# Looks and guards spread over the units, first half's output statistics on ScalarE, and six of the compares on GpSimd

**Trace summary.** The page is one execution under the profiler, slowest core; times in us unless marked ns, Lnnn a source line. Parts: engine busy times, 40 slices in busy tenths (PEclk is TensorE's granted clock), DMA queues, the critical chain, the costliest instruction groups (busy, mean ns, idle before and its releaser), DMA issues.

```text
span 228.8 us, 8579 instructions; the slowest of 8 cores (227.5 to 228.8 us)
## 1 busy us (share of the span) xinstructions
PE 177.3 (78%) x3866; PEld 170.0 (74%) x3866; DVE 185.5 (81%) x379; ACT 185.0 (81%) x175; POOL 143.1 (63%) x114
## 2 busy tenths in 40 slices
PE   8999798765817997988699999799789949991000
PEld 8787586765817987987599999799789949990000
DVE  2033869996799899999999899989979897999930
ACT  2639999999999999981999999999999997043050
POOL 1130019899898998999999999946301940499100
PEclk9997999999795999999889999999979997997555
DMA  6999998560696565859000110000000000004141
GB/s 177 287 124 77 80 87 80 167 203 4 97 79 53 52 52 44 77 98 281 16 3 3 66 34 3 3 6 3 3 3 3 6 1 3 6 3 134 49 142 55
DMA packets 7962, 15.22 MB, mean 67 GB/s; under 512 B 624, under 2 KB 5488, under 8 KB 7920
## 3 DMA queue, kind: packets, MB, share of 16 engines
q0 software_dynamic: 1152, 4.19, 23.0%
q1 hardware_dynamic: 6624, 10.16, 15.3%
q10 hardware_dynamic: 144, 0.26, 0.5%
HBM read 25.04 MB, written 2.16 MB: 119 GB/s over the span
## 4 chain that ended last, share of the span: by engine, by line
ACT 55%; DVE 26%; PE 11%; issue 5%; DVEq 0%; ACTq 0%
ACT Us L417 54%; DVE Lm L647 5%; DVE Gm L646 5%; PE acc L470 3%; DVE seen L653 3%; PE acc L571 2%; PE acc L486 2%; DVE st L710 1%; PE acc L578 1%; PE acc L580 1%; DVE hx L678 1%; DVE acc L665 1%; DVE acc L675 1%; DVE acc L673 1%; DVE st L696 1%
## 5 line engine op out<-in xcount | busy, mean ns | idle before, releaser
L417 ACT ACTIVATE Us<-sB,dpos 128x1024 fp8e4<-128x1024 f32 x128 | 167.8, 1457 | 9.5 <-DVE Lm L647 5.6
L578 PE MATMUL acc<-Xh,Lm 128*128 128x65 f16 x1024 | 140.6, 199 | 1.1 <-issue 1.1
L580 PE MATMUL acc<-Xh,Lm 128*128 128x65 f16 x1024 | 140.4, 199 | 0.0
L580 PEld LDWEIGHTS acc<-Xh,Lm 128*128 128x128 fp8e4 x1024 | 104.6, 102 | 0.0
L578 PEld LDWEIGHTS acc<-Xh,Lm 128*128 128x128 fp8e4 x1024 | 103.4, 101 | 1.3 <-issue 1.2
L571 PE MATMUL acc<-Xh,Gm 128*128 128x130 f16 x512 | 70.6, 228 | 18.9 <-issue 13.2
L574 PE MATMUL acc<-Xh,Gm 128*128 128x65 f16 x512 | 70.4, 196 | 6.2 <-DVE Lm L647 6.2
L576 PE MATMUL acc<-Xh,Gm 128*128 128x65 f16 x512 | 70.4, 199 | 0.0
L571 PEld LDWEIGHTS acc<-Xh,Gm 128*128 128x128 fp8e4 x512 | 52.3, 102 | 20.1 <-issue 18.8
L574 PEld LDWEIGHTS acc<-Xh,Gm 128*128 128x128 fp8e4 x512 | 51.5, 101 | 6.7 <-DVE Lm L647 6.7
L646 DVE TENSOR_TENSOR Gm<-Us,Mt 128x2048 uint32<-128x2048 uint32 (+1 forms) x18 | 43.1, 2395 | 10.3 <-ACT Us L417 8.8
(11 more groups left out here) (119 smaller groups left out, 196.2 us busy)
## 6 DMA issues: line engine op xcount, KB each, us to landing
Mt<-adj_cols POOLq DMA_DIRECT2D x8, 512.0 KB, 11.6
sB<-score_rows SPq DMA_DIRECT2D x6, 512.0 KB, 8.2
xT<-x_cols SPq DMA_DIRECT2D x4, 512.0 KB, 6.7
xT<-x SPq DMA_DIRECT2D x2, 1024.0 KB, 7.4
out<-xT SPq DMA_DIRECT2D x1, 1024.0 KB, 4.9
out<-xT SPq DMA_DIRECT2D x1, 512.0 KB, 3.5
out<-xT SPq DMA_DIRECT2D x1, 384.0 KB, 3.2
wc<-w_cols ACTq DMA_DIRECT2D x1, 256.0 KB, 3.4
```

Of the source, the lines that this page charges most:

```text
L417: last = nc.scalar.activation(Us[:, q, :, c], sB[:, n % SCORE_ROWS, :], ACT.Relu, bias=dpos[:, h, 4 * q + c:4 * q + c + 1], scale=BIG, sat ...
L578: nc.tensor.matmul(acc[:, bank, l:l + E1], lower, v[:, PAIR:PAIR + E1], start=False, stop=False, skip_group_check=True)
L580: last = nc.tensor.matmul(acc[:, bank, l:l + E1], lower, v[:, PAIR + E1:2 * PAIR], start=False, stop=final, skip_group_check=True)
```

**Old kernel.**

| | before |
|---|---|
| time, median of 3 runs | 232.16 us (231.72 to 232.67) |
| the profiled execution: its own time, its span | 230.59 us, 228.8 us |
| spans of the 8 cores | 227.5 to 228.8 us |
| TensorE (PE) busy | 177.3 us, 78% |
| VectorE (DVE) busy | 185.5 us, 81% |
| ScalarE (ACT) busy | 185.0 us, 81%, of which compares 167.8 us |
| GpSimd (POOL) busy | 143.1 us, 63% |
| chain that ended last | ScalarE 55%, VectorE 26%, TensorE 11% |

**Computes.**

```python
    def _L0_gnn_ref(nodes_embed, node_adj, W, a_src, a_dst, bias, ln_gamma, ln_beta):
        import jax, jax.numpy as jnp
        import numpy as np
        B, N, D = (8, 1024, 256)
        H, HO = (4, 64)
        T = 5
        NEG = -1000000000.0
        EPS = 1e-06
        h = jnp.einsum('bnd,hde->bhne', nodes_embed, W)
        e_src = jnp.einsum('bhne,hte->bhtn', h, a_src)
        e_dst = jnp.einsum('bhne,hte->bhtn', h, a_dst)
        n_types = a_src.shape[1]
        weight = jnp.zeros(h.shape[:2] + (h.shape[2], h.shape[2]), dtype=h.dtype)
        for t in range(n_types):
            mask = (node_adj == t + 1).astype(h.dtype)[:, None]
            weight = weight + mask * (e_src[:, :, t, :, None] + e_dst[:, :, t, None, :])
        weight = jax.nn.leaky_relu(weight, negative_slope=0.01)
        weight = jnp.where(node_adj[:, None] == 0, NEG, weight)
        attention = jax.nn.softmax(weight, axis=-1)
        dst = jnp.einsum('bhij,bhje->bhie', attention, h) + bias[None, :, None, :]
        out = jax.nn.relu(dst) + h
        mu = out.mean(axis=-1, keepdims=True)
        var = out.var(axis=-1, keepdims=True)
        out = (out - mu) / jnp.sqrt(var + EPS) * ln_gamma[None, :, None, :] + ln_beta[None, :, None, :]
        b, hh, n, e = out.shape
        return out.transpose(0, 2, 1, 3).reshape(b, n, hh * e)
```

**Change tried.** The looks at the adjacency, one to a unit in units 1 to 4 and two in units 1 and 6, replace three in a row in unit 2; `largest` goes to unit 5, and both guards to unit 7. In units 5, 6 and 7 GpSimd makes one of the four compares of each of the last two slots (is-greater times 0x38, written as bytes), ahead of the layer norm of unit n-3, so that ScalarE makes 14 instead of 16. The mean and variance of the first half's output rows are taken by ScalarE, with Copy and Square passes that accumulate, after its last compare; VectorE turns them into factors after the first half of the last evacuation. Unit 7's last two slots get masks one by one, and TensorE takes them in order without the split into two groups of tiles. At the start, the last sum of the columns of x goes from ScalarE to VectorE, and three exponentials from ahead of the last four compares of unit 0 to behind the first of them.

```diff
+POOL_UNITS = (5, 6, 7)
...
-    TAIL = [(0, 4), (4, 4)]
...
+                if n - SCORE_ROWS in POOL_UNITS:
+                    sp.wait_ge(u_pool, 2 * POOL_UNITS.index(n - SCORE_ROWS) + 2)
...
+            def compare(n, q):
+
+                h, k = ORDER[n][1], 4 * n + q
+                if n == POOL_UNITS[0]:
+                    pool.wait_ge(dneg_set, 1)
+                pool.wait_ge(sB_in[n], 16)
+                pool.wait_ge(gl_done, k + 1 - U_SLOTS)
+                G.tensor_scalar(Us[:, q, :, 3].bitcast(U8), sB[:, n % SCORE_ROWS, :], dneg[:, h, 4 * q + 3:4 * q + 4], float(EDGE),
+                                ALU.is_gt, ALU.mult).then_inc(u_pool, 1)
+
             for n in range(UNITS - 1):
+                if n + 3 in POOL_UNITS:
+                    for q in (2, 3):
+                        compare(n + 3, q)
                 head_apply(n)
...
+            def exponents():
+
+                act.wait_ge(dd_done, 1)
+                for dst, src, scale in ((Bx[:, 0], dd[:], 1.0), (Bx[:, 1], dd[:], SLOPE), (rowf[:], sm[:], SLOPE - 1.0)):
+                    nc.scalar.activation(dst, src, ACT.Exp, scale=scale).then_inc(exp_done, 1)
...
-                for c in range(4):
+                for c in range(3 if n in POOL_UNITS and q >= 2 else 4):
                     last = nc.scalar.activation(Us[:, q, :, c], sB[:, n % SCORE_ROWS, :], ACT.Relu,
                                                 bias=dpos[:, h, 4 * q + c:4 * q + c + 1], scale=BIG, saturate=False)
+                    if (n, q, c) == (0, 3, 0):
+                        exponents()
                 last.then_inc(u_done, 1)
...
             for n in range(UNITS):
                 for q in range(Q):
                     compare(n, q)
-                    if (n, q) == (0, 0):
-                        sum_features(Q - 1)
-                    if (n, q) == (0, 2):
-                        act.wait_ge(dd_done, 1)
-                        for dst, src, scale in ((Bx[:, 0], dd[:], 1.0), (Bx[:, 1], dd[:], SLOPE), (rowf[:], sm[:], SLOPE - 1.0)):
-                            nc.scalar.activation(dst, src, ACT.Exp, scale=scale).then_inc(exp_done, 1)
                     if 2 <= n < 7 and q == 3:
                         head_deviation(n - 2)
             head_deviation(5)
-            deviation(mv[:, :, 1], rs2[:], var2, std2, 1, epsO)
-            head_deviation(6)
-            normalise(0, 0, 6, rs2, 1)
+
+            def spare(t):
+
+                return sB[:, (UNITS - 2 - t // 4) % SCORE_ROWS, t % 4 * D:(t % 4 + 1) * D]
+
+            act.wait_ge(u_done, 4 * (UNITS - 1))
+            act.wait_ge(res, 4)
+            for t in range(HT):
+                last = nc.scalar.activation(spare(t), xr[:, t, :], ACT.Copy, accum_out=s1[:, t:t + 1])
+            last.then_inc(sum1, 1)
+            act.wait_ge(mean1, 1)
+            for t in range(HT):
+                last = nc.scalar.activation(spare(t), xr[:, t, :], ACT.Square, bias=mneg[:, t:t + 1], accum_out=s2[:, t:t + 1])
+                if t == 3:
+                    head_deviation(6)
+            last.then_inc(sum2, 1)
+            act.wait_ge(sum2, 1)
+            nc.scalar.activation(rs2[:], s2[:], ACT.Sqrt, bias=epsO[:, 0:1], scale=1.0 / D).then_inc(std2, 1)
             deviation(mvh[:, 0:4, 1], rsh[:, 0:4], varh, stdh, 1, epsH)
-            normalise(0, 6, 2, rs2, 1).then_inc(y_done, 1)
+            normalise(0, 0, 4, rs2, 1)
             deviation(mvh[:, 4:8, 1], rsh[:, 4:8], varh, stdh, 2, epsH)
+            normalise(0, 4, 4, rs2, 1).then_inc(y_done, 1)
             deviation(mvt[:, 0:4, 1], rst[:, 0:4], vart, stdt, 1, epsO)
...
-            def sums(n, i, tiles_of=range(HT)):
+            def sums(n, i):
...
-                for t in tiles_of:
+                for t in range(HT):
...
-            for n in range(UNITS - 1):
-                for q in range(Q):
-                    sums(n, q)
-            for q in range(2):
-                sums(UNITS - 1, q)
-            for t0, nt in TAIL:
-                for q in range(2, Q):
-                    sums(UNITS - 1, q, range(t0, t0 + nt))
+            for n in range(UNITS):
+                for i in range(Q):
+                    sums(n, i)
...
+                if n in POOL_UNITS and q >= 2:
+                    dve.wait_ge(u_pool, 2 * POOL_UNITS.index(n) + q + w - 2)
...
-                dve.wait_ge(used, 8 * n + (8 if t0 + nt == HT else 6))
+                dve.wait_ge(used, 8 * n + (8 if t0 + nt == HT else 7))
...
+            def first_means():
+
+                dve.wait_ge(sum1, 1)
+                V.tensor_scalar(mneg[:], s1[:], -1.0 / D, None, ALU.mult).then_inc(mean1, 1)
+
+            def first_factors():
+
+                dve.wait_ge(mean1, 1)
+                dve.wait_ge(std2, 1)
+                chain(V.reciprocal(rs2[:], rs2[:]))
+                V.tensor_tensor(nmr[:, 0, :], mneg[:], rs2[:], ALU.mult).then_inc(nm_done, 1)
...
-            for i in range(4):
+            for i in range(2):
+                take_features(i)
+            dve.wait_ge(x_in[Q - 1], 16)
+            V.tensor_reduce(xpart[:, :, Q - 1], xT[:, Q - 1], AX.X, ALU.add).then_inc(x_summed, 1)
+            for i in range(2, 4):
...
                 masks(n, 0)
-                if 4 <= n <= 6:
+                if n == 1:
+                    V.tensor_scalar(dneg[:], sd[:, :, 1, :], -1.0, None, ALU.mult).then_inc(dneg_set, 1)
+                    look(1)
+                if n <= 4:
                     look(n + 1)
+                if n == 5:
+                    largest(2, HT, HT)
                 if n == 6:
+                    look(6)
+                    look(7)
+                if n < 7:
+                    masks(n, 2)
+                else:
+                    score_guard()
                     edge_guard()
-                if n == 7:
-                    dve.wait_ge(res, 4)
-                    out_stats(0, 0, HT)
-                    out_variance(0, HT, mv, var2, 1)
-                masks(n, 2)
-                if n == 1:
-                    look(1)
-                if n == 2:
-                    largest(2, HT, HT)
-                    score_guard()
-                    for m in range(2, 5):
-                        look(m)
+                    masks(n, 2, 1)
+                    masks(n, 3, 1)
                 if n >= 2:
                     head_factors(n - 2)
                 unit(n - 1)
+                if n == 7:
+                    first_means()
                 head_stats(n - 1)
-            out_factors(0, 0, HT, mv, rs2, std2, 1)
             head_factors(6)
...
             last_stats(0, 4, 1)
+            first_factors()
             evacuate(n, 4, 4)
```

More of the change, by code:

```diff
@@ L11 @@
 U32 = mybir.dt.uint32
+U8 = mybir.dt.uint8
 I32 = mybir.dt.int32
@@ L19 @@
 EDGE4 = 0x38383838
+EDGE = 0x38
 NOT_EDGE4 = 0xC7C7C7C7
@@ L140, in fast_pass @@
         dpos = sb("dpos", [P, H, TILES])
+        dneg = sb("dneg", [P, H, TILES])
         Bx = sb("Bx", [P, 2, H, TILES])
@@ L150, in fast_pass @@
         st2 = sb("st2", [P, HT, 6])
-        mv = sb("mv", [P, HT, 2])
+        s1 = sb("s1", [P, HT])
+        s2 = sb("s2", [P, HT])
+        mneg = sb("mneg", [P, HT])
         mvt = sb("mvt", [P, HT, 2])
@@ L210, in fast_pass @@
         u_done = sem("u_done")
+        u_pool = sem("u_pool")
+        dneg_set = sem("dneg_set")
         gl_done = sem("gl_done")
@@ L217, in fast_pass @@
         res = sem("res")
-        var2 = sem("var2")
+        sum1 = sem("sum1")
+        mean1 = sem("mean1")
+        sum2 = sem("sum2")
         std2 = sem("std2")
```

**Estimate beforehand.** From 80 us on, ScalarE's compares and VectorE's masks set the end; TensorE's waits for masks cap the gain at 6.2 us. Sum: -6.2 + 0.6 (GpSimd in unit 5) + 0.3 (statistics) = -5.3 us, so 226.9 us, range 224.2 to 230.3.

**Outcome.** Run time went up by 3.3%.

The changed kernel takes 239.53 us (239.13 to 241.29) against 232.22 us beside it: 1.033 times as long, 95% interval 1.0301 to 1.0359. The prediction said 226.9 us and faster; it was wrong in direction.

The account below looks back on a forecast made before the run.

Parts of the forecast that it names:

- The price of a compare: GpSimd's compares in units 5 to 7: estimated at 1.3 to 5 us each, from a tensor-scalar over 520 elements.
- It fits, since GpSimd was idle for long: GpSimd's compares fit its idle time from 151 us on, just barely in unit 5: 0.6 us lost.
- Taking 7.9 us off ScalarE: Six compares moved to GpSimd in units 5 to 7 relieve ScalarE by 7.9 us; VectorE limits, so 2.1 counted.
- The stall of 5.57 us ahead of unit 4: ScalarE's idle time there goes once looks are spread; 4.4 us counted as gained when unit 5's second masks begin.
- Statistics on ScalarE: Output statistics, 16 ScalarE passes of about 0.51 us while waiting for the last evacuation: 0.3 us lost at second square root.
- The strongest way to the other side: GpSimd compares at 5 us or more delay masks of units 5 to 7 by 3 us each, TensorE's clock sags: about 234 us; slower 0.06.

**Why the prediction was wrong.**

**The main cause: the six compares that went to GpSimd.** The changed kernel takes 239.53 us, 3.3% more than before. With the compares back on ScalarE and all else as changed it takes 230.84 us, which is the time of the kernel before on that chip (230.61 us; ratio 1.0007, 0.9979 to 1.0035). The compares alone on the kernel before make it 1.8% slower (1.0133 to 1.0234). The traces show where they cost. In unit 5 VectorE stands 1.8 to 5.8 us, by core, for GpSimd's bytes. The second masks of units 5 and 6 grow longer beside GpSimd (6.4 us a pair, against 5.5 and 4.6 without its compares). And GpSimd, late from there on, does a layer norm while VectorE makes the last masks: the four half masks take 7.4 us against 4.6 without GpSimd's compares, and the guards ahead of them 5.0 against 3.5. Why the compares cost 3.2% in the changed kernel and 1.8% in the kernel before isn't taken apart.

**The price of a compare was mis-sized.** The prediction took 1.3 us alone to 5 us beside VectorE's masks, from a multiply-add. Measured were 4.04 us alone and up to 8.08 beside masks, 31 to 33 us for the six on each core. With multiply and add in place of is-greater and multiply, and all operands kept, an instruction took 1.45 us. The Trainium skill (GPSIMD Engine Reference, 4.1 Engine selection) puts one-input operations roughly at line rate; the multiply-add agrees with its 1.45 us for 1024 elements, the is-greater at 4.04 doesn't.

**"It fits, since GpSimd was idle for long" counted room as a sum.** The wait list of GpSimd before has the room, and that of after has no such row left:

```profile
POOL xT L347 <- DVE rs L705: 30.5, 4, 14.1
```

30.5 us of idle time stood against some 32 us of compares and layer norms that also grew slower: nothing was left over. More than that, the room began only at 151 us, behind the place of unit 5's compares: VectorE wanted these at 149.9 us and had them at 155.5, on the slowest core. The prediction charged 0.6 us; 1.8 to 5.8 was measured. With compares in units 6 and 7 only, that wait is 0.74 us or less, but the kernel still is 2.0% slower (1.0147 to 1.0260).

**What a late GpSimd does to VectorE was left out of the sum.** The prediction had seen that GpSimd's operation takes 0.64 or 2.56 us according to VectorE, but not the other direction. A mask of two inputs takes 2.28 us alone and 3.1 to 3.4 beside GpSimd. The Trainium skill (SBUF — State Buffer, Who interferes with whom) says that a VectorE instruction with two SBUF inputs contends with a GpSimd instruction that reads SBUF; the trace agrees, with 1.22 and 2.07 to 2.31 us for one and the same half mask.

**Taking 7.9 us off ScalarE was counted as 2.1 us gained, and gained nothing.** With all compares on ScalarE, and the rest as changed, VectorE waited for ScalarE 1.1 to 2.5 us in units 6 and 7, so about that much was to be had. With GpSimd's instruction made cheap (1.45 us) these waits were gone, but the masks beside GpSimd took 3.8 us longer, and the last masks began at 191.9 us, 3.7 later than with none of these on GpSimd at 188.2. The help for ScalarE slowed VectorE by more than it gave.

**The stall of 5.57 us ahead of unit 4 was worth less than the 4.4 us counted.** Its cause was rightly read: VectorE's looks and guards in a row. But those stood where VectorE would otherwise have waited for TensorE: with them gone it waited 8.19 us on the slowest core, and unit 1's evacuation began at 93.94 us instead of 95.65. At unit 5's second masks, where the 4.4 us were to show, 1.6 were gained with all of the change but the compares (148.5 against 150.1 us in the median core), and 0.9 with looks and guards spread alone. That last kernel took the same time as before (ratio 0.9997, 0.9964 to 1.0029). All of the change but the compares brought the last masks from 192.4 to 188.2 us in the median core, and the median core's span from 228.1 to 226.0, yet the slowest core of each execution stayed where it was (229.1 against 228.8). Why the cores then differ more isn't settled. They differ in how long VectorE waits for TensorE at unit 1's evacuation, from none to 8.2 us, but their spans don't follow it: a core without that wait took 226.9 us, one with 7.65 us of it 224.9.

**Statistics on ScalarE were to cost 0.3 us and cost more.** From the last masks to VectorE's end it takes 30.1 us with them, without GpSimd's compares, against 28.2 before. VectorE now makes the means (1.25 us), waits 0.65 us for a square root that stands behind ScalarE's passes, and 0.52 us for TensorE, which no longer takes the last tiles in two groups; one product of the last rows got 0.75 us shorter. How much of this belongs to the statistics alone no run separates.

**The strongest way to the other side was named, at 234 us.** It was that a byte compare at 5 us or more holds back the masks of three units by 3 us each, with a lower TensorE clock. It was of the right kind, but got a chance of 0.06 and too small a price: 9 us on top of the forecast of 226.9 is 235.9 us even without the clock, and it had nothing for the masks slowed at the end. TensorE's clock is not the main cause. With the compares alone on the kernel before, no core stood below 0.87, and it was 1.8% slower. In the profiled execution of the changed kernel, cores at 0.87 to 0.90 have spans of 233.2 to 235.0 us, already 5 to 7 above before, and those at 0.79 to 0.80 have 236.3 to 237.5. It may add some 2 us; the runs don't settle how much.

**What to carry to other kernels.**

Before work goes to an idle engine, look for a row with the same operation, not one of the same instruction with another operation, and ask when its idle time falls, not how much of it there is. Then price what it does to its neighbour: where two engines slow one another, as VectorE and GpSimd do here, busy time moved to the idle one can be paid again on the full one. And work that fills a wait for a third engine isn't removed by moving it; look what would end that wait next.

**What the runs showed of the hardware.**

GpSimd's is-greater with multiply over 128x1024 f32 took 4.04 us undisturbed, multiply with add 1.45 us, with the same operands and the same strided byte output.

TensorE's granted clock stood at 0.81 of full speed, between its two levels of 1.2 and 2.4 GHz, over long busy stretches on some cores, and at 1.00 on others. Stretches of 20 us of the changed kernel's slowest core, core 6, and one of core 2 in the same execution (PE busy, weight loads, VectorE, ScalarE, GpSimd, clock, DMA share, GB/s):

```profile
120.00:140.00 20.00, 20.00 (x494) 20.00 (x492) 19.73 (x30) 17.90 (x16) 19.28 (x11) 0.81 0.08 29
140.00:160.00 20.00, 20.00 (x592) 20.00 (x589) 14.15 (x24) 17.29 (x14) 19.59 (x8) 0.81 0.02 4
```
```profile
120.00:140.00 20.00, 20.00 (x552) 20.00 (x549) 19.76 (x28) 19.77 (x17) 19.37 (x10) 1.00 0.10 29
```
